# A four-layer graph network on one core: PSUM operands in the gather passes, one setup block, one relation pipeline

**Trace summary.** One profiled execution on the slowest core, in us unless ns is written; L12 is line 12 of the kernel. 1 busy time (PEld: TensorE's weight loads), 2 busy tenths in 40 slices (PEclk: granted clock), 3 DMA queues, 4 the chain that ended last, 5 costly groups with the idle time before them and its releaser, 6 DMA issues. The chain is left out here.

```text
span 9903.2 us, 151998 instructions
## 1 busy us (share of the span) xinstructions
PE 7208.4 (73%) x34582; PEld 5568.9 (56%) x34582; DVE 4971.3 (50%) x12398; ACT 1950.4 (20%) x5096; POOL 7033.3 (71%) x6298
## 2 busy tenths in 40 slices
PE   0466566665777777769889888888850389999998
PEld 0355555554444444437777777777740267777776
DVE  3444444445677777762222222222224267777776
ACT  1011111111122222222222222222210112222221
POOL 0677777776777777767888888888860277777775
PEclk6555555555555555557777777777765555555555
DMA  3422222222333333334444444444444233333332
GB/s 115 162 66 66 66 66 66 66 66 63 82 87 87 87 87 87 87 94 55 55 56 55 56 55 56 55 56 55 56 71 136 69 89 91 91 93 91 92 91 68
DMA packets 836506, 766.48 MB, mean 77 GB/s; under 512 B 142123, under 2 KB 728537, under 8 KB 836296
## 3 DMA queue, kind: packets, MB, share of 16 engines
q0 software_dynamic: 376576, 415.18, 24.5%
q1 hardware_dynamic: 396808, 298.65, 9.9%
q10 hardware_dynamic: 62912, 50.63, 1.6%
HBM read 538.59 MB, written 225.30 MB: 77 GB/s over the span
## 5 line engine op out<-in xcount | busy, mean ns | idle before, releaser
L1449 POOL DMA_INDIRECT scat<-msg_out,msg_idx x1568 | 2418.8, 1543 | 492.3 <-issue 346.3
L2028 POOL DMA_INDIRECT soft_rows<-proj,soft_slot x1568 | 1497.2, 955 | 962.7 <-ACT soft_slot L2049 494.3
L734 POOL DMA_INDIRECT L_rows<-H,L_slot x1568 | 1568.1, 1000 | 762.8 <-issue 477.0
L998 POOL DMA_INDIRECT L_rows<-H,L_slot x1568 | 1534.0, 978 | 497.0 <-issue 477.3
L1541 PE MATMUL msg_ps_msg<-msg_hb,msg_lhs 128*128 128x128 f32 x6272 | 1601.0, 437 | 1.6 <-DVE msg_lhs L1514 1.6
L1541 PEld LDWEIGHTS msg_ps_msg<-msg_hb,msg_lhs 128*128 128x128 f32 x6272 | 1493.1, 328 | 188.2 <-issue 185.9
L1514 DVE SCALAR_TENSOR_TENSOR msg_lhs<-msg_dst_sp,msg_node,msg_ps_c 128x512 f32<-128x512 f32 x784 | 551.2, 745 | 2034.7 <-ACT msg_dst_sp L1469 2029.6
L873 PE MATMUL L_sum<-L_onehot,L_rows 128*128 128x64 f32 x3136 | 703.2, 399 | 799.8 <-DMA L_rows<-H,L_slot 786.7
L873 PEld LDWEIGHTS L_sum<-L_onehot,L_rows 128*128 128x128 f32 x3136 | 644.0, 304 | 889.4 <-DVE L_hi_hot L807 401.5
L1203 PE MATMUL L_sum<-L_onehot,L_rows 128*128 128x64 f32 x3136 | 761.6, 425 | 470.0 <-DMA L_rows<-H,L_slot 435.6
L1203 PEld LDWEIGHTS L_sum<-L_onehot,L_rows 128*128 128x128 f32 x3136 | 698.0, 327 | 663.4 <-issue 440.6
(11 more groups left out here) (361 smaller groups left out, 10323.5 us busy)
## 6 DMA issues: line engine op xcount, KB each, us to landing
L_rows<-H,L_slot POOLq DMA_INDIRECT x3136, 2.5
msg_hb<-HB SPq DMA_DIRECT2D x392, 128.0 KB
soft_at_in<-in_edge_attr_dram SPq DMA_DIRECT2D x391, 128.0 KB
scat<-L_zeros SPq DMA_DIRECT2D x64, 408.0 KB, 5.4
rel_parts<-scat SPq DMA_DIRECT2D x200, 128.0 KB, 2.7
HB<-L_prod ACTq DMA_DIRECT2D x49, 512.0 KB, 3.0
scat<-msg_out,msg_idx POOLq DMA_INDIRECT x1568, 3.3
soft_rows<-proj,soft_slot POOLq DMA_INDIRECT x1568
```

The source lines that it names most:

```text
L734: pool.indirect_dma_start(rows[:, k, j, :], None, t["H0"], bass.IndirectOffsetOnAxis(ap=slot[:, k, j:j + 1], axis=0)).then_inc(gathered[k] ...
L998: pool.indirect_dma_start(rows[:, k, j, :], None, t["H1"], bass.IndirectOffsetOnAxis(ap=slot[:, k, j:j + 1], axis=0)).then_inc(gathered[k] ...
L1449: pool.indirect_dma_start(t["scat"][j], bass.IndirectOffsetOnAxis(ap=idx[:, k, j:j + 1], axis=0), out[:, k, j, :], None, compute_op=ALU.ad ...
L2028: pool.indirect_dma_start(rows[:, s % SC, j, :], None, t["proj"], bass.IndirectOffsetOnAxis(ap=slot[:, s, j:j + 1], axis=0)).then_inc(gath ...
```

**Old kernel.**

| what | value |
|---|---|
| median of three runs | 9899.51 us |
| profiled execution, its own time and span | 9904.95 us, 9903.2 us |
| busy: PE, DVE, ACT, POOL | 73%, 50%, 20%, 71% |
| 1400 to 2400 us (GRU pass): PE, DVE, POOL busy | 598.03, 491.68, 725.29 us |
| 3400 to 4400 us (GCN pass): PE, DVE, POOL busy | 730.67, 712.49, 761.72 us |
| 7900 to 9800 us (attention): PE, DVE, POOL busy of 1900 | 1707.83, 1317.71, 1440.23 us |
| 7400 to 7600 us (relation norm): DVE busy, DMA share, rate | 120.83 us, 0.48, 138 GB/s |
| 100 to 200 us (first norm): DVE busy, DMA share, rate | 32.99 us, 0.40, 131 GB/s |
| one steady GpSimd gather call in the GRU and GCN passes, shortest | 0.94 us, and 0.30 us to the next |

**Reference program.**

```
h = relu(layernorm(x))                      # first norm
x = x + L0(h)   # GRU over the sums of h[src] @ W_msg.T + an embedding per edge type
h = relu(layernorm(x))
x = x + L1(h)   # GCN: sums of norm * h[src], a product, a layer norm
h = relu(layernorm(x))
x = x + L2(h)   # relations: four bases, message norm_e * (coef_e . bases) h[dst], summed by src
h = relu(layernorm(x))
x = x + L3(h)   # attention: softmax over each destination's edges, product, layer norm
```

**Modification.** Four things are done. In the gather passes the row of column numbers (`iota`), and in the GCN pass the triangle `before`, are copied once into a PSUM bank, and the comparisons and the mask product read them there. Index setup, first norm and weights become one block: x is loaded in four chunks by ScalarE's queue beside the index loads, VectorE does the statistics, then the index work, then the weights. The relation norm and the projection become one unrolled pipeline of 25 turns with loads three turns ahead; two adds take the place of the strided reduce. In three passes the semaphore credits that let the first gathers go are given ahead of the clearing of the accumulators.

```diff
-def one_hot(v, t, out, g, w, op=ALU.is_equal):
+def one_hot(v, t, out, g, w, op=ALU.is_equal, columns=None):
     rel = bcast(t["dst_rel"][:, ds(g * J, J)], 2, W)
-    window = bcast(t["iota"][:, 0:W], 1, J)
+    window = bcast(t["iota"][:, 0:W] if columns is None else columns[:, 0:W], 1, J)
...
 # GRU pass, VectorE
+            v.tensor_copy(ps_columns[:, 0:P], t["iota"][:, :]).then_inc(start, 1)
...
-                one_hot(v, t, onehot[:, k, :, :], g, w)
+                one_hot(v, t, onehot[:, k, :, :], g, w, columns=ps_columns)
                 v.tensor_tensor(kind[:, k, :, :], bcast(type9[:, ds(g * J, J)], 2, T9),
-                                bcast(t["iota"][:, 0:T9], 1, J), ALU.is_equal)
-                rel, io = bcast(t["lo"][:, ds(g * J, J)], 2, P), bcast(t["iota"][:, 0:P], 1, J)
+                                bcast(ps_columns[:, 0:T9], 1, J), ALU.is_equal)
+                rel, io = bcast(t["lo"][:, ds(g * J, J)], 2, P), bcast(ps_columns[:, 0:P], 1, J)
...
-                                bcast(t["iota"][:, 0:HI], 1, J), ALU.is_equal).then_inc(made, 1)
+                                bcast(ps_columns[:, 0:HI], 1, J), ALU.is_equal).then_inc(made, 1)
...
 # GRU and GCN pass, TensorE; in the attention pass VectorE's sem_inc(x_made, B) moves in the same way
+            pe.sem_inc(multiplied, R)
             pe.wait_ge(counts, 3)
...
-            pe.sem_inc(multiplied, R)
...
 # GCN pass, VectorE
-            v.memset(acc, 0.0).then_inc(added, 1)
             v.memset(zeros[:, :, :], 0.0).then_inc(degrees, 1)
...
+            v.memset(acc, 0.0).then_inc(added, 1)
...
+            v.tensor_copy(ps_columns[:, 0:P], t["iota"][:, :]).then_inc(consts, 1)
+            v.tensor_copy(ps_columns[:, P:2 * P], before[:, :]).then_inc(consts, 1)
...
-                one_hot(v, t, onehot[:, s % U, :, :], g, w).then_inc(made, 1)
+                one_hot(v, t, onehot[:, s % U, :, :], g, w, columns=ps_columns).then_inc(made, 1)
...
-                link(v.tensor_tensor(same_b[:, :, :], same[:, :, :], bcast(before[:, :], 1, J), ALU.mult))
+                link(v.tensor_tensor(same_b[:, :, :], same[:, :, :], bcast(ps_columns[:, P:2 * P], 1, J), ALU.mult))
...
 # the relation stage: relation_norm_phase and product_block give way to
+def relation_project_phase(nc, S, t):
+    TURNS, WD, DEPTH = S.NTP // Q, F + HEADS, 3
...
+        def _(sp):
+            for i in range(TURNS):
+                k = i % DEPTH
+                if i >= DEPTH:
+                    sp.wait_ge(dv, 1 + (i - DEPTH) * E + 2 + Q)
+                for q in range(COPIES):
+                    sp.dma_start(parts[:, k, q, :].rearrange("p (n f) -> p n f", n=Q), tiles_of(t["scat"][q], i * Q, Q)).then_inc(loaded[k], 16)
+                sp.dma_start(x_q[:, k, :, :], tiles_of(t["X2"], i * Q, Q)).then_inc(loaded[k], 16)
...
+            def sum_copies(i):
...
+                link(v.tensor_tensor(parts[:, k, 0:HALF, :], parts[:, k, 0:HALF, :], parts[:, k, HALF:COPIES, :], ALU.add))
+                link(v.tensor_tensor(total[:, :, :].rearrange("p n f -> p (n f)"), parts[:, k, 0, :], parts[:, k, 1, :], ALU.add))
...
+                norm_constants(link, v, stats, mean, var, tmp)
...
+            for i in range(TURNS):
+                sum_copies(i)
+                if i:
+                    add_bias(i - 1)
...
+                scale(i)
+            add_bias(TURNS - 1)
...
 # ScalarE, in each turn: root, store of the products before, relu, copy of hT, stores of X3 and H3T
+                act.activation(var[:, :], var[:, :], ACT.Sqrt).then_inc(acted, 1)
...
+                for q in range(Q):
+                    act.activation(h_q[:, q, :], res[:, i % 2, q, :], ACT.Relu, bias=mean[:, q:q + 1], scale=var[:, q:q + 1]).then_inc(acted, 1)
+                act.wait_ge(pe_done, i * 2 + 1)
+                act.activation(hT[:, i % 2, :], ps_h[:, :], ACT.Copy).then_inc(acted, 1)
...
 # the program
-        setup_phase(nc, S, a["src"], a["dst"], a["edge_type_9"], a["edge_type_50"], t)
-        first_norm_phase(nc, S, a["x"], t)
-        weights_phase(nc, S, a, t)
+        setup_phase(nc, S, a, t)
...
-        relation_norm_phase(nc, S, t)
+        relation_project_phase(nc, S, t)
```

More of the change, by code:

```diff
@@ L85, in bcast, with norm_constants, setup_phase @@
     return ap.broadcast_to(shape)
-def setup_phase(nc, S, src, dst, type9, type50, t):
-    NB, NGP = S.NB, S.NGP
+def norm_constants(link, v, stats, mean, var, tmp):
+    link(v.tensor_tensor(mean[:, :], stats[:, :, 1], stats[:, :, 4], ALU.add), False)
+    link(v.tensor_tensor(tmp[:, :], stats[:, :, 1], stats[:, :, 4], ALU.subtract), False)
+    link(v.tensor_tensor(var[:, :], stats[:, :, 2], stats[:, :, 5], ALU.add))
+    link(v.tensor_scalar(mean[:, :], mean[:, :], 0.5, None, ALU.mult), False)
+    link(v.scalar_tensor_tensor(tmp[:, :], tmp[:, :], 0.25, tmp[:, :], ALU.mult, ALU.mult), False)
+    link(v.tensor_scalar(var[:, :], var[:, :], 1.0 / F, EPS, ALU.mult, ALU.add))
+    link(v.tensor_tensor(var[:, :], var[:, :], tmp[:, :], ALU.add))
+def setup_phase(nc, S, a, t):
+    NB, NGP, NT, N, TR = S.NB, S.NGP, S.NT, S.N, S.NR // P
+    src, dst, type9, type50, x = a["src"], a["dst"], a["edge_type_9"], a["edge_type_50"], a["x"]
     full, rest = S.E // GE, S.E % GE
+    full_n, rest_n = N // P, N % P
+    CHUNKS = 4
+    cuts = [full_n * q // CHUNKS for q in range(CHUNKS + 1)]
+    ends = cuts[:CHUNKS] + [TR]
     with ExitStack() as c:
@@ L125, in setup_phase @@
         taken, stored = sem("taken"), sem("rows_stored")
-        block = c.enter_context(nc.Block())
+        xs, stats = sb("xs", [P, TR, F]), sb("n0_stats", [P, NT, 6])
+        mean, var, tmp = sb("n0_mean", [P, NT]), sb("n0_var", [P, NT]), sb("n0_tmp", [P, NT])
+        x_in, x_out, h_out = [sem(f"n0_x_in{q}") for q in range(CHUNKS)], [sem(f"n0_x_out{q}") for q in range(CHUNKS)], sem("n0_h_out")
+        n0_step, normed = sem("n0_step"), sem("n0_normed")
+        square = [("L0_gnn_W_msg", 0, "msg_wT", 0), ("L1_gnn_W", 0, "gcn_wT", 0), ("L3_gnn_W_out_w", 0, "out_wT", 0),
+                  ("L3_gnn_W_proj_w", 0, "node_wT", 0)]
@@ new lines, in setup_phase @@
+        square += [("L0_gnn_W_ih", q, "ih_wT", q) for q in range(3)] + [("L0_gnn_W_hh", q, "hh_wT", q) for q in range(3)]
+        nat, edge_nat = sb("w_natural", [P, len(square), F]), sb("w_edge_natural", [P, 2, ED])
+        bias2, msg_b = sb("w_bias2", [P, 3 * F]), sb("w_msg_b", [P, F])
+        comps, alpha = sb("w_comps", [T50, BASES]), sb("w_alpha", [T50, 1])
+        by_head, spot = sb("w_by_head", [P, HEADS]), sb("w_spot", [P, F])
+        ps_w = [c.enter_context(nc.psum_tensor(f"w_ps{k}", [P, 512], F32)) for k in range(2)]
@@ new lines, in setup_phase @@
+        ps_head = c.enter_context(nc.psum_tensor("w_ps_head", [P, 512], F32))
+        w_loaded, w_turned, w_taken, w_step, w_by_head = (sem(f"w_{n}") for n in ("loaded", "turned", "taken", "step", "by_head_made"))
+        block = c.enter_context(nc.Block())
+        row = lambda ap, n=P: ap.rearrange("(a f) -> a f", a=1).broadcast_to([n, ap.shape[0]])
+        loads = [(nat[:, m, :], a[w][q * P:(q + 1) * P, 0:F]) for m, (w, q, _, _) in enumerate(square)]
+        loads += [(edge_nat[:, h, :], a["L3_gnn_W_proj_w"][:, F:F + ED]) for h in range(2)]
@@ new lines, in setup_phase @@
+        loads += [(t["bases"][:, (b % 2 * 2 + b // 2) * F:(b % 2 * 2 + b // 2 + 1) * F], a["L2_gnn_bases"][b])
+                  for b in range(BASES)]
+        loads += [(t["gate_b"][:, 0:3 * F], row(a["L0_gnn_b_ih"])), (bias2[:, :], row(a["L0_gnn_b_hh"])),
+                  (comps[:, :], a["L2_gnn_comps"]), (alpha[:, :], a["L2_gnn_alpha"]),
+                  (t["gcn_b"][:, :], row(a["L1_gnn_b"])), (t["gcn_gamma"][:, :], row(a["L1_gnn_gamma"])),
+                  (t["gcn_beta"][:, :], row(a["L1_gnn_beta"])), (t["proj_b"][:, 0:F], row(a["L3_gnn_W_proj_b"])),
+                  (t["attn"][:, :], row(a["L3_gnn_attn_vec"].rearrange("h d -> (h d)"))),
+                  (t["out_b"][:, :], row(a["L3_gnn_W_out_b"])), (t["out_gamma"][:, :], row(a["L3_gnn_ln_gamma"])),
+                  (t["out_beta"][:, :], row(a["L3_gnn_ln_beta"]))]
@@ L129, in setup_phase @@
+        for j in range(J):
+            own = slice(DEN * j, DEN * j + T9)
+            loads += [(msg_b[own, :], row(a["L0_gnn_b_msg"], T9)), (t["embed_b"][own, :], a["L0_gnn_edge_embed"])]
         parts = [(b, min(P, full - b * P)) for b in range(NB) if full > b * P]
@@ L150, in _ @@
                                  a[full * GE:S.E].rearrange("(g e) -> g e", g=1)).then_inc(loaded, 16)
+            for m, (to, of) in enumerate(loads):
+                if m == len(loads) - 2 * J:
+                    sp.wait_ge(w_step, 2)
+                sp.dma_start(to, of).then_inc(w_loaded, 16)
+            for q in range(CHUNKS):
+                sp.wait_ge(normed, max(0, min(ends[q + 1], NT)))
+                sp.dma_start(t["H0"].rearrange("(n p) f -> p n f", p=P)[:, ends[q]:ends[q + 1], :], xs[:, ends[q]:ends[q + 1], :]).then_inc(h_out, 16)
```

(224 more changed lines are left out.)

213 lines of the change are left out of this document (21 added, 192 removed).

**Effect.** The edit saved 5.1% of the run time.

The kernel after takes 9392.85 us, the median of four runs (9390.74 to 9394.78), against 9900.35 us for the kernel before beside it: a ratio of 0.9487, 95% interval 0.947 to 0.9503. The prediction was 9395 us.

A forecast was written before the change was run, and what follows sets the result against it. The prediction took GpSimd's chain of gather calls to bound both gather passes, its waits holding up the rest. Gains of 70 + 35 + 120 + 35 + 245 = 505 us gave 9395 us, between 9300 and 9490.

The forecast's parts named there:

- GpSimd's pace sets the passes: Gather passes: both bound by GpSimd, 1568 calls each, 0.30 us apart with hardly any other wait; TensorE and VectorE have slack.
- A second SBUF operand on VectorE stretches GpSimd's calls: GRU and GCN gather passes: with columns in PSUM, calls fall to about 955 ns, gaining 70 us and about 35 us.
- The setup: Before the first gather: overlapped loads and two barriers fewer bring it near 175 us, 120 us sooner, early credits included.
- The relation stage: Between relation messages and attention pass: 25 turns of 9 us, so 485 us becomes about 240, a gain of 245.
- the GCN start: Start of the GCN gathers: early credits give some 15 us more there.
- the first four terms: GRU calls 70 us, GCN calls 35, setup 120, early credits in GCN and attention 35; the last is the relation stage, 245.
- The way I had named to a slower kernel: Gather passes: PSUM reads double VectorE's comparisons and limit both, ending near 10000 us; held unlikely, chance of slower 0.02.

**Why the prediction was right, and which of its terms were not.**

The main cause is that GpSimd, which paces three of the passes by issuing gathers one after another, stood still or was stretched for 512 us less by the traces, in three places that add up almost without loss: ahead of its first gather (152 us: 128 from the merged setup, 24 from the semaphore credits given ahead of the clearing), in the gather calls of the GRU and GCN passes (120 us net), and between the last scatter and the first attention gather (226 us: 198 from the pipelined relation stage, 28 from the credits). The start of the GCN gathers gives 18 more. Nothing came back from later stages: the last stretch, from the last gather to the end, is 78.8 us against 79.0.

**GpSimd's pace sets the passes: right.** With the early credits taken away again, the three passes started 21, 17 and 27 us later, kept their lengths within 4 us, and the kernel took 9448.1 us, 55 more than the changed kernel's 9392.85 by the medians and 65 by the traces. Where a pass is bound by one engine from first call to last, its start counts in full, even while the first consumers are still waiting for a cleared accumulator.

**A second SBUF operand on VectorE stretches GpSimd's calls: right.** With only the column numbers and the triangle read from SBUF again, the calls went from 946 to 998 ns (GRU) and from 956 to 985 (GCN), the two passes grew by 81 and 46 us, and the kernel took 9517.87 us, while VectorE's own operations stayed within 2%. Over the whole GRU pass 342 of 1568 calls took over 0.97 us before and 54 after, and what these took above 0.944 us each fell from 88.2 to 4.0 us, which is the gain of the pass. The timeline shows which calls: in 600 us of the GRU pass of the kernel before, 98 of 461 calls took over 0.97 us, and each of them began while a VectorE operation with two SBUF operands was running and ended 0.80 to 0.84 us after that operation's end. Of 98 calls that began during one of the three large comparisons of the pass, 0.17 us or more before its end, 91 were long; in the same stretch after it was none of 116, and the 15 long calls left there began during the GRU's own sums and products, which still read two SBUF tiles. So what matters is the operation under way when a call begins, not any overlap. The Trainium skill, page "SBUF — State Buffer", section "SBUF: two separate sides", says that VectorE and GpSimd share one port pair as an exclusive lock: of a VectorE operation with two SBUF inputs (this only against a GpSimd operation that reads SBUF) and a GpSimd operation, whichever starts first has the pair for its whole length, and the other waits. The trace agrees for GpSimd's calls, 0.94 us at rest and up to 1.47 behind such an operation. It does not agree in the other direction: the last of the three large comparisons took 561 ns on average where it began during a call and 564 elsewhere, so here VectorE did not wait. I had put 70 us on the GRU pass and it was 84: I took the attention pass's 955 ns as what would be left, while the GRU pass came down to 946. The GCN pass gave 36 us for my 35.

**The setup: mechanism right by the traces, gain too small.** No run undid this part alone; its 128 us are the difference of the two traces. I expected the first gather near 175 us, with the credits; it came at 144.4. I had counted 125 us of VectorE's work in the first 300 us, but that held the 21.8 us clearing of the accumulator and the first masks, which lie behind the first gather now. Up to that clearing VectorE was busy 100 of 272 us before, and 90 of 144 after. What went is waiting: before, VectorE stood 64.3 us between the first norm and the weights and 53 us for the loads of the indices and of x, and after, its longest waits there are 20.2 us for ScalarE's root and 18.4 for the chunks of x. The overlap is seen in the DMA engines too: their share over the first 50 us is 0.89 against 0.24 before.

**The relation stage: the step that failed.** I sized a turn at 9 us from 2.1 MB at some 290 GB/s and from VectorE's work, and so expected 240 us between the scatters and the attention pass, and 20 less with the credits. It was 261.0 with the credits, at 10.05 us a turn. Neither transfers nor VectorE's work (some 5.4 us a turn, estimated from 130.71 us busy in 170 us at 7.0 us a turn, where I had said about 7.3) set the turn: the sum of turn i waited on a semaphore that also counted the store of the products of turn i-2, which ScalarE issues only in turn i-1 and which lands 6.3 us later (7186.25 to 7192.52). VectorE stood 79.6 us in 23 such waits. With that store counted on a semaphore of its own a turn took 7.0 us, the stretch 205.3 and the kernel 9334.89 us, 58 less. The term could have been found in the code of the change: one wait counts the stores of three buffers, of which VectorE is about to write only one.

**The sum came out because terms offset each other.** Setup with its credits gave 32 us more than I put on it, the two passes 15 more and the GCN start 3 more; the stage between scatters and attention pass, credits included, gave 226 us for my 265. The 9395 us forecast and the 9392.85 measured agree more closely than the terms do. That is luck in the sum: 50 us too little on the first four terms against 39 too much on the last. The way I had named to a slower kernel, PSUM reads that double VectorE's comparisons, did not come up: the one-hot comparison takes 418 ns with its columns in PSUM, 423 before.

Putting the two old relation stages back alone cost 211 us (9603.92): 192 in the stage itself and 14 in the attention pass, whose calls went from 957 to 966 ns though its code was the same: in the 600 us compared, its calls began more often, and earlier, within a VectorE scan with two SBUF inputs.

**What to carry to other kernels.**

Where GpSimd issues a chain of indirect transfers and paces a pass, look at the mean of its calls against the shortest, and at what VectorE was doing when the long ones began. Here the excess was 60 ns of 1000 in the GRU pass and 38 of 978 in the GCN pass, and moving constant operands to PSUM took away 54 and 22 of it at no cost to VectorE; what is left is other operations with two SBUF inputs and, in the GCN pass, one call of 13 us. Give the paced engine its first credits ahead of any clearing that it does not touch. And in a pipeline give each buffer its own semaphore: a wait that also counts a later store of another buffer set the turn here (10.0 us in place of 7.0).

**What the runs showed that was not expected.**

The first gather call of the GCN pass takes 13.06 us in the kernel after, in one call, while VectorE clears that pass's accumulator. POOL's and VectorE's lines of that timeline:

```profile
2141.93 13.06 POOL L978 DMA_INDIRECT L_rows<-H,L_slot  x1 [2.44 <-ACT L_slot L993]
...
2142.41 10.94 DVE L1056 MEMSET sums_c<- 128x13056 f32 x1 [2.67 <-issue]
...
2153.26 0.91 DVE L1058 CAST L_src_f<-src_i 128x1568 f32<-128x1568 int32 x1
```

It is the same in each of the runs that kept the early credits (13.06 to 13.07 us) and gone with the late ones (longest call 1.17 us). The same overlap does nothing in the GRU pass, whose clearing of 21.8 us has calls of 0.94 to 1.10 us running beside it:

```profile
144.31 21.82 DVE L762 MEMSET sums_a<- 128x26112 f32 x1 [6.01 <-issue]
```

So a clearing as such does not hold a gather. This call ends 0.82 us after the conversion of indices behind the clearing, as far as the stretched calls of the GRU pass end after the operation that held them, and so it does in each of those runs within 0.01 us. That points to the conversion without showing it; why the call stood from its start, 11 us before the conversion began, was not tried. By its length it takes back 12 of the 18 us that the earlier start gives in this pass; but the pass was only 3.5 us shorter without it (1971.7 us with the late credits, 1975.2 here), the median call there being 947 ns and not 944, as in all passes of that execution.

The attention pass's mean call moved between 956 and 966 ns over kernels with the same code there, worth 14 us. Where it was longest, more calls began during VectorE's scan with two SBUF inputs, and earlier in it (14 calls of 1.60 us in 600 us, against 9 of 1.28); what shifts the calls against the scan stays open.
